# A decoder layer with 16 heads of 8: the two heads of a pair on two partition halves in the cross-attention steps

## What was changed

In cross steps a head of a pair has its own half of the partitions: rows 0 to 47 (first head) or 64 to 111 (second head) hold the three parts, followed by the row that meets the mask and the row for the maximum. A score product of a beat is now one head with all 256 keys, in two products of 256 columns; the maximum product of a beat is the other head of its pair, with all 256 queries. The products of a beat alternate: score, maximum, score, maximum. The other TensorE work of a step stands behind beats 2, 6, 11 and 14. The loads of a cross unit and its constant rows follow the new layout. Local steps keep their layout; where a local step makes the maxima of a cross unit, two at a time, their halves alternate too.

```diff
 class Cross:
-    QK, PV_B, OT, VM, OX, PV_A, Y = 2, 2, 6, 7, 10, 12, 14
+    QK, PV_B, OT, VM, OX, PV_A, Y = 2, 2, 6, 6, 11, 11, 14
...
-        QT = sb("QT", [P, SLOTS, 2, PAIRS, S], BF16)
-        KT = sb("KT", [P, SLOTS, PAIRS, S], BF16)
+        QK = sb("QK", [P, SLOTS, 3, PAIRS, S], BF16)
+        QT, KT = QK[:, :, 0:2], QK[:, :, 2]
...
+                def max_half(n, t):
+
+                    u, k = max_unit(n)
+                    j, pr, s = 1 - k % 2, k // 2, u % SLOTS
+                    r = slice(64 * j, 64 * j + HROWS + 1)
+                    last = nc.tensor.matmul(bank(3 + n % 3)[:, t * S:(t + 1) * S], QK[r, s, 0, pr, t * P:(t + 1) * P],
+                                            QK[r, s, 2, pr, :], start=True, stop=True)
+                    if t == 1:
+                        last.then_inc(m_ps, 1)
+
+                def score_half(i, k, kt):
+                    j, pr, s = k % 2, k // 2, i % SLOTS
+                    r = slice(64 * j, 64 * j + HROWS + 2)
+                    last = nc.tensor.matmul(bank((before(i) + k) % 3)[:, kt * S:(kt + 1) * S],
+                                            QK[r, s, 2, pr, kt * P:(kt + 1) * P], QK[r, s, 0, pr, :], start=True, stop=True)
+                    if kt == 1:
+                        last.then_inc(s_ps, 1)
...
-                    if is_cross(u):
-                        t, pr = k % 2, k // 2
-                        for j in range(2):
-                            last = nc.tensor.matmul(o[:, j * S:(j + 1) * S], QT[r, s, j, pr, t * P:(t + 1) * P],
-                                                    KT[r, s, pr, :], start=True, stop=True)
...
-                    if is_cross(i):
-                        pr, kt = k // 2, k % 2
-                        last = nc.tensor.matmul(o.rearrange("p (j q) -> p j q", j=2), KT[r, s, pr, kt * P:(kt + 1) * P],
-                                                QT[r, s, :, pr, :], start=True, stop=True)
...
+                def cross_beat(i, k):
+
+                    ms = list(max_range(i, k))
+                    score_open(i, k)
+                    score_half(i, k, 0)
+                    for m in ms:
+                        max_open(m)
+                        max_half(m, 0)
+                    score_half(i, k, 1)
+                    for m in ms:
+                        max_half(m, 1)
...
-                                                            probs[:, 8 * half + 2 * r + kt, m * S:(m + 1) * S],
+                                                            probs[:, 8 * half + 2 * r + m, kt * S:(kt + 1) * S],
...
+                    if is_cross(u):
+                        for j in range(2):
+                            sp.dma_start(QK[64 * j:64 * j + HROWS, u % SLOTS, 0:3:2].rearrange("p n r t -> p n (r t)"),
+                                         kept.rearrange("(n s) (c j r) t -> j (s c) n (r t)", n=2, j=2, r=PAIRS)[j]
+                                         ).then_inc(st_in[u % SLOTS], 16)
+                        return
```

More of the change, by code:

```diff
@@ L23 @@
 MASK_ROW, MAX_ROW = ROWS, ROWS + 1
+HROWS = ROWS // 2
+ONE_TWICE = 1.0 + 0x3F80 / 2.0 ** 23
 WINDOWS = (0, 0, W, 2 * W)
@@ L115, in decoder_kernel @@
         eps = sb("eps", [P, TPB])
-        ones_row = sb("ones_row", [2, 512], BF16)
-        zero_row = sb("zero_row", [1, 512], BF16)
+        ones_row = sb("ones_row", [1, PAIRS * S], BF16)
         mask_r = sb("mask_r", [1, B * S], BF16)
@@ L206, in stack_in @@
         def stack_in(u):
-            return 16 * sum(4 if is_cross(e) else 3 for e in range(u % SLOTS, u + 1, SLOTS))
+            return 16 * sum(5 if B <= e < B + SLOTS else 3 for e in range(u % SLOTS, u + 1, SLOTS))
         Q_READY, CONST_ALL = 1, 3
@@ L275, in max_late_scores @@
                     return last
+                def max_half(n, t):
[13 more added lines that the diff above has]
+                        last.then_inc(s_ps, 1)
                 def max_unit_mms(n):
                     u, k = max_unit(n)
+                    max_open(n)
+                    if is_cross(u):
+                        for t in range(2):
+                            max_half(n, t)
+                        return
                     o, s = bank(3 + n % 3), u % SLOTS
                     r = slice(0, ROWS + 1)
-                    max_open(n)
-                    if is_cross(u):
-                        t, pr = k % 2, k // 2
-                        for j in range(2):
-                            last = nc.tensor.matmul(o[:, j * S:(j + 1) * S], QT[r, s, j, pr, t * P:(t + 1) * P],
-                                                    KT[r, s, pr, :], start=True, stop=True)
-                    elif k < 4:
+                    if k < 4:
                         nc.tensor.matmul(o, identb[:], causal[:].unsqueeze(1).to_broadcast([P, 4, P]),
@@ L306, in max_late_pair, with score_open @@
                         max_late_scores(m).then_inc(m_ps, 1)
-                def scores(i, k):
+                def score_open(i, k):
                     n = before(i) + k
-                    o, s = bank(n % 3), i % SLOTS
-                    r = slice(0, ROWS + 2)
                     if k == 0:
@@ L315, in scores @@
                         pe.wait_ge(s_exp, n - 2)
-                    if is_cross(i):
-                        pr, kt = k // 2, k % 2
-                        last = nc.tensor.matmul(o.rearrange("p (j q) -> p j q", j=2), KT[r, s, pr, kt * P:(kt + 1) * P],
-                                                QT[r, s, :, pr, :], start=True, stop=True)
[L320 to L332, removed]
+                def scores(i, k):
+                    o, s = bank((before(i) + k) % 3), i % SLOTS
+                    r = slice(0, ROWS + 2)
+                    score_open(i, k)
+                    c = k // 2
+                    on_pe = k % 2 == 0
+                    if on_pe:
+                        nc.tensor.matmul(o.rearrange("p (h q) -> p h q", q=W), identb[:],
+                                         tri_k[:, min(c, 1), :].unsqueeze(1).to_broadcast([P, 8, W]),
+                                         start=True, stop=False, skip_group_check=True)
+                    for x in range(4):
+                        pr = 4 * (k % 2) + x
+                        last = nc.tensor.matmul(o[:, x * P:(x + 1) * P].rearrange("p (j q) -> p j q", j=2),
+                                                KT[r, s, pr, WINDOWS[c]:WINDOWS[c] + P],
+                                                QT[r, s, :, pr, W * c:W * (c + 1)],
+                                                start=not on_pe, stop=(not on_pe or x == 3), skip_group_check=True)
                     last.then_inc(s_ps, 1)
@@ L340, in late_pair @@
                     return len(ns) == 2 and ns[1] < 8 * B and ns[0] % 8 in (4, 6)
+                def cross_beat(i, k):
+                    ms = list(max_range(i, k))
+                    score_open(i, k)
+                    score_half(i, k, 0)
[5 more added lines that the diff above has]
+                        max_half(m, 1)
                 def beat(i, k):
+                    if is_cross(i):
+                        cross_beat(i, k)
+                        return
                     scores(i, k)
@@ L348, in beat @@
                         return
-                    for m in max_range(i, k):
+                    ms = list(max_range(i, k))
+                    if len(ms) == 2 and is_cross(max_unit(ms[0])[0]):
+                        for m in ms:
+                            max_open(m)
+                        for t in range(2):
+                            for m in ms:
+                                max_half(m, t)
+                        return
+                    for m in ms:
                         max_unit_mms(m)
@@ L701, in row @@
                     act.wait_ge(mT_sb, u + 1)
-                    act.dma_start(QT[MAX_ROW:MAX_ROW + 1, u % SLOTS].rearrange("p j r t -> p (j r) t"),
-                                  mT[:, u % 2, :]).then_inc(m_row[u % 2], 16)
+                    if is_cross(u):
+                        dst = QK[HROWS + 1:P:64, u % SLOTS, 0]
+                    else:
+                        dst = QT[MAX_ROW:MAX_ROW + 1, u % SLOTS].rearrange("p j r t -> p (j r) t")
+                    act.dma_start(dst, mT[:, u % 2, :]).then_inc(m_row[u % 2], 16)
                 act.dma_start(wp[:, 0:2, :].rearrange("p n d -> p (n d)"), wpack[:, 0:2 * D]).then_inc(w_in, 16)
                 act.dma_start(wp[:, 2:4, :].rearrange("p n d -> p (n d)"), wpack[:, 2 * D:4 * D]).then_inc(wv_in, 16)
[L707 to L711, removed]
+                act.wait_ge(s_const, 1)
+                act.dma_start(KT[MAX_ROW:MAX_ROW + 1].rearrange("p s r t -> p s (r t)"),
+                              ones_row[:].unsqueeze(1).to_broadcast([1, SLOTS, PAIRS * S])).then_inc(rows_in, 16)
+                act.wait_ge(s_dc, Q_READY)
+                act.dma_start(KT[MASK_ROW:MASK_ROW + 1].rearrange("p s r t -> p s (r t)"),
```

(20 more changed lines are left out.)

## The computation

```python
x = x + local_attn(layernorm(x))               # windows of 64, previous and own chunk
x = x + cross_attn(layernorm(x), ctx, ctx, mask)
x = x + ffn(layernorm(x))                      # ternary weights, 8-bit activations, conv of 3, silu

# cross_attn, for each of 8 sequences and 16 heads
scores = einsum('bnlh,bnph->bnlp', q, k) / sqrt(8)      # 256 x 256
attn = softmax(where(mask, scores, -1e8), axis=-1)
out = einsum('bnlp,bnph->bnlh', attn, v)                # then Wo and a bias
```

## Where the time went without the edit

| | before |
|---|---|
| time, median of 2 runs | 305.45 us (304.41 to 306.49) |
| the profiled execution: time, span | 304.36 us, 302.6 us |
| TensorE matmul busy | 278.4 us (92%) |
| VectorE busy | 221.9 us (73%) |
| ScalarE busy | 165.9 us (55%) |
| GpSimd busy | 142.2 us (47%) |
| share of TensorE in the chain that ended last | 66% |
| granted TensorE clock, mean | 0.976 |

### One profiled run, no edit

One profiled execution on the slowest core, in us unless ns is written; L12 is line 12 of the kernel. 1 busy time (PEld: TensorE's weight loads), 2 busy tenths in 40 slices (PEclk: granted clock), 3 DMA queues, 4 the chain that ended last, 5 costly groups with the idle time before them and its releaser, 6 DMA issues.

```text
span 302.6 us, 8593 instructions
## 1 busy us (share of the span) xinstructions
PE 278.4 (92%) x3311; PEld 180.3 (60%) x3311; DVE 221.9 (73%) x558; ACT 165.9 (55%) x333; POOL 142.2 (47%) x219
## 2 busy tenths in 40 slices
PE   5588979999899999999999999999989998999993
PEld 2455667887777877775666565555545454554551
DVE  7858656767756689887877787878663379998774
ACT  2541345555564545667767667668677832333322
POOL 7786988295594764949575400000063423330000
PEclk9959899999999999999999999999999999999997
DMA  6677567768765654444254400000000000000001
GB/s 184 190 207 215 159 177 214 229 188 250 205 173 170 196 161 135 121 118 132 85 160 123 138 3 1 3 1 3 0 3 2 1 1 9 20 17 27 20 17 35
DMA packets 34583, 30.97 MB, mean 102 GB/s; under 512 B 3020, under 2 KB 30572, under 8 KB 34416
## 3 DMA queue, kind: packets, MB, share of 16 engines
q1 hardware_dynamic: 33672, 29.99, 34.2%
q10 hardware_dynamic: 872, 0.44, 0.5%
HBM read 16.53 MB, written 13.63 MB: 100 GB/s over the span
## 4 chain that ended last, share of the span: by engine, by line
PE 66%; DVE 13%; issue 5%; POOL 4%; ACT 4%; SPq 3%; DMA 3%; ACTq 1%; DVEq 0%; POOLq 0%
PE ps L368 10%; PE ps L318 8%; PE ps L285 7%; PE ps L433 7%; PE ps L381 6%; PE ps L329 4%; DMA stack_parts<-low 3%; PE ps L408 2%; PE ps L271 2%; DVE negm L806 2%; ACT probs L633 2%; PE ps L392 2%; PE ps L324 2%; DVE probs L886 2%; DVE hm L873 2%
## 5 line engine op out<-in xcount | busy, mean ns | idle before, releaser
L806 DVE TENSOR_REDUCE negm<-ps 128x2 bf16<-128x512 f32 (+1 forms) x192 | 122.9, 690 | 47.8 <-PE ps L285 20.5
L633 ACT ACTIVATE probs<-ps 128x512 f32<-128x512 f32 x192 | 103.9, 610 | 32.8 <-PE ps L329 19.0
L318 PE MATMUL ps<-QT,KT 98*128 98x512 bf16 x128 | 47.5, 382 | 4.2 <-ACT probs L633 4.0
L285 PE MATMUL ps<-KT,QT 97*128 97x256 bf16 x256 | 47.7, 272 | 0.7 <-DVE negm L806 0.2
L433 PE MATMUL ps<-tapw,xqT 128*128 128x512 f32 x96 | 44.1, 592 | 0.0
L285 PEld LDWEIGHTS ps<-KT,QT 97*128 97x128 bf16 x256 | 23.7, 98 | 15.4 <-DVE negm L806 3.3
L1049 POOL TENSOR_TENSOR ve<-mv,eps 128x2 f32<-128x2 f32 x8 | 1.6, 197 | 64.1 <-DVE mv L843 64.1
L368 PE MATMUL ps<-probs,V 128*32 128x256 f32 x512 | 30.9, 382 | 0.7 <-ACT probs L633 0.7
L671 ACT ACTIVATE probs<-ps 128x512 f32<-128x512 f32 x16 | 9.6, 598 | 33.2 <-PE ps L433 31.0
L433 PEld LDWEIGHTS ps<-tapw,xqT 128*128 128x128 f32 x96 | 18.2, 190 | 15.0 <-issue 14.3
L329 PE MATMUL ps<-QT,KT 98*128 98x128 bf16 x256 | 23.1, 219 | 0.0
(11 more groups left out here) (135 smaller groups left out, 505.9 us busy)
## 6 DMA issues: line engine op xcount, KB each, us to landing
stack_parts<-high SPq DMA_DIRECT2D x32, 192.0 KB, 3.0
QT<-stack_parts SPq DMA_DIRECT2D x32, 192.0 KB
KT<-stack_parts SPq DMA_DIRECT2D x16, 384.0 KB
stack_parts<-mid SPq DMA_DIRECT2D x32, 128.0 KB, 2.9
stack_parts<-low SPq DMA_DIRECT2D x16, 128.0 KB, 3.1
CT<-in_ctx_t_dram SPq DMA_DIRECT2D x1, 1024.0 KB, 6.8
out_dram<-probs SPq DMA_DIRECT2D x16, 64.0 KB, 1.5
tapw<-in_taps_dram SPq DMA_DIRECT2D x1, 768.0 KB, 7.0
```

The source lines that it names most:

```text
L285: last = nc.tensor.matmul(o[:, j * S:(j + 1) * S], QT[r, s, j, pr, t * P:(t + 1) * P], KT[r, s, pr, :], start=True, stop=True)
L318: last = nc.tensor.matmul(o.rearrange("p (j q) -> p j q", j=2), KT[r, s, pr, kt * P:(kt + 1) * P], QT[r, s, :, pr, :], start=True, stop=True)
L633: nc.scalar.activation(probs[:, k, :], bank(n % 3), ACT.Exp, scale=SCALE).then_inc(s_exp, 1)
L806: nc.vector.tensor_reduce(dst, src, AX.X, ALU.max, negate=True).then_inc(m_max, 1)
```

## On the chip

The edit cost 3.3% of the run time.

The kernel became slower: 313.88 us (median of 11 runs, 312.69 to 317.14) against 304.56 us before (median of 10). The ratio is 1.0327, 95% interval 1.0272 to 1.0382. The profiled execution took 314.21 us, its span is 312.5 us. Medians are of all runs; ratios leave out executions that were disturbed, so the two can differ by some tenths of a per cent.

The account below looks back on a forecast made before the run. TensorE was taken as the limit where the change acts, VectorE after it. Six cross steps at 1.4 us less save 8.4 us: 305.45 - 8.4 = 297 us, range 291 to 304.

Parts of the forecast that it names:

- the two halves work at the same time: Cross steps: score and maximum products on different partition halves overlap; a beat falls from 0.44 to about 0.22 us, by halving.
- the other work may stand at four beats as well as at six: Other TensorE work of a cross step: the sum to 297 us has no term for its new places.
- VectorE would then be the limit, idle only 0.6 us twice a step: Cross steps: TensorE's step falls to about 10.2 us, VectorE limits with 11.1 us, idling about 0.6 us twice a step.
- The forecast step: A cross step with full maxima, units 8 to 13: about 12.3 us, 1.4 less than 13.73; six steps give 8.4 us.
- up to three maxima, 1.9 us of work, in store: VectorE, with three banks: at most 1.9 us in store, against 1.86 us of group products and a 0.41 us gap.
- loads and stores stay off the path: Whole kernel: loads and stores stay off the path; the sum has no time for them.
- the last two steps, with nothing to pair, stay as they were: Last two cross steps: few or no maxima to pair with, so no gain counted; only six steps gain.
- The way to the other side: Cross steps: halves don't overlap, 0.41 us gaps at two more places in eight steps, 6.6 us more, 312 us; slower 0.06.

## Afterwards

### Why the prediction was wrong

The prediction was 297 us, a gain of 8.4 us; the kernel got 9.3 us slower. The main cause is a part of the change that the prediction gave no price: moving the other TensorE work of a cross step from six beats to four. With it put back at six beats, and the rest of the change kept, the kernel took 307.1 us in place of 313.9. The 2.6 us that its trace is still longer than the one before are a gain of 3.55 us in cross steps 8 to 13 against a loss of 4.86 in the local steps 5 to 7 and 1.36 in the last two cross steps and the feed-forward block.

Steps are counted from 0, and the cross steps are 8 to 15. A group is the run of products of probabilities times values for half a unit; a step has two.

**That the two halves work at the same time, so that a beat falls from 0.44 to 0.22 us: right.** In the kernel after, the six score halves of three beats start within 0.56 us, with six maximum halves beside them. With the maxima put on the half of the scores, so that the products of one beat could not overlap (those of neighbouring beats still did), the kernel took 321.9 us.

**That the other work may stand at four beats as well as at six: wrong, and the main cause of the result.** The sum gave the new places no price at all. Put back at six beats, with everything else of the change kept, the kernel took 307.1 us, a ratio to before of 1.0088 in place of 1.0327: 6.7 of the 9.3 us. The four places alone, in the kernel before, took 307.7 us (ratio 1.0134). Clean cross steps, without projections of queries and keys for later units and at full clock, show both parts of the change:

| us per step | six places | four places |
|---|---|---|
| scores and maxima one after the other (kernel before, and it with new places) | 13.73 | 14.08 |
| scores and maxima on two halves | 13.06 | 13.71 |

The overlap takes 0.67 us off a step at six places; the four places give 0.65 of it back. In the three steps 8 to 10, which are not clean, they cost 5.6 us (46.16 us against 40.55 with six places), and two groups at half the clock are 2.8 us of it (3.15 and 3.38 us in place of 1.86). The clock is not what makes the difference between the two kernels: in the three executions of the kernel after with the highest mean granted clock (0.983 and 0.984) it still took 312.7 to 312.9 us, while with six places, at 0.972 to 0.990, no run took more than 309.2. Which of the moved pieces of work costs most was not tried.

**That VectorE would then be the limit, idle only 0.6 us twice a step: the term of the sum that was too small.** The forecast step was VectorE's 11.1 us of work and 1.2 us of waits, 12.3 us. In steps 11 to 13 of the kernel after it waited 8.0 us for maximum products in six waits, 1.33 us each, hardly less than before (8.2 us, 1.37 each; the 2.00 us from which the prediction started is one long wait of step 10). With six places it was 6.8 us, 1.13 each, and the step 13.06 us. So even with six places the six steps 8 to 13 gained 3.55 us and not 8.4.

The prediction let VectorE have up to three maxima, 1.9 us of work, in store when a group begins. But scores and maxima alternate, and three score banks hold three beats. TensorE fills them in 0.7 us and then waits for ScalarE; while it stands it makes no maxima either, and VectorE uses up its store. In one step of the kernel after, VectorE had 0.6 us of work left when the closing group began, and stood for 1.75 us behind it. This wait of TensorE, in front of beat 10, is the longest, 1.25 us for its products (1.5 us for their weight loads): ScalarE copies the maxima, issues their transfer and copies the values there before it frees a bank, and beat 10 has to come before the group at 11. No engine is the limit throughout; they take turns. Over the three steps TensorE's products stood for ScalarE and VectorE 1.4 us before, 6.4 after and 3.7 with six places. The Trainium skill, "TensorEngine Tiling (Array Packing)", section "PSUM Bottleneck", warns that tiling speeds up TensorE but not the emptying of PSUM. The trace agrees: the exponentials still take 0.51 us each (2.56 for five; before, 2.60 for five) and the maxima 0.63 (1.90 for three; before, 3.87 for six).

**That loads and stores stay off the path: wrong by the traces, with the reason only in part settled.** In local steps 5 to 7, before the cross steps begin, the kernel after loses 4.4 us. The chain of the kernel after shows where (start, duration, what; L420 is the group of a local step; "issue" is time in which TensorE waited for nothing that the profile shows):

```profile
93.43 0.58 PE ps L420 x32
94.02 2.17 issue
96.19 0.65 PE ps L420 x32
...
98.18 0.43 PE ps L340
...
102.62 0.22 PE ps L340
```

TensorE stops for 2.17 us in the middle of the group that opens local step 5 (0.59 us at the same place before), then runs on at half speed until about 101 us (L340 takes 0.43 us, later 0.22); the two are some 3.2 us. The other 1.25 us are in the two local steps that make cross maxima.

What TensorE waits for can be read from the packets of the queue that the profile calls "instruction". Ahead of this place each trace has one packet of 16 KB in it. Times are from the start of the group before, the closing one of local step 4:

| run | packet starts, us | packet ends, us | stop, us |
|---|---|---|---|
| before, with longer loads | 0.59 | 1.68 | none |
| after, with six places and shorter loads | 0.92 | 2.00 | none |
| before, with four places | 0.93 | 2.33 | 0.05 |
| before | 2.08 | 3.03 | 0.59 |
| after | 2.73 | 4.32 | 2.17 |
| after, with six places | 3.32 | 4.88 | 2.60 |
| after, with six places and plain local maxima | 3.77 | 5.25 | 3.15 |

The later the packet, the longer the stop, nearly one for one, and in the five traces with a stop TensorE goes on 1.3 to 1.6 us after the packet's end. This fits TensorE standing there until its next instructions have come. Why the packet comes late is not shown. In the kernel after the transfers of data are 97% busy during the stop, with stores that stand in the queue behind the load of a cross unit. Each such load now fills one half of the partitions, and it is slower. The transfers in 2 us around such a load by itself, first before, then after:

```profile
DMA packets 154, 0.50 MB, mean 250 GB/s; under 512 B 32, under 2 KB 32, under 8 KB 154
```

```profile
DMA packets 88, 0.32 MB, mean 162 GB/s; under 512 B 9, under 2 KB 9, under 8 KB 88
```

The run with the maxima on the half of the scores has the same loads and does not stop there, though its packet ended at 3.79 us; but ahead of the same group TensorE waited 1.72 us for the transfer of the maxima, which was issued 0.7 us after such a load and took 6.32 us, where the median of such transfers before is 1.8 us:

```profile
89.46 6.32 DMA QK<-mT
```

So with these loads a transfer was on the path in this run. With a third of each load left out (and six places) the stop was gone from the trace and the median fell from 307.1 to 304.9 us; with 360 KB more for each cross unit the kernel before took 1.06% longer (0.59 to 1.53%), but its one trace shows no stop. Both traces are of the fastest run of their kernel. Even the kernel with six places and the shorter loads is not faster than before (ratio 1.0030, 0.9989 to 1.0071). The Trainium skill, "SBUF — State Buffer", section "Door 1: The DMA port swizzle", says that partitions 0 to 63 reach only half of the ports that transfers use, and 64 to 127 the other half. The rates agree in direction, 162 and 195 GB/s after against 229 to 283 before; no run here shows that the ports are the reason.

**That the last two steps, with nothing to pair, stay as they were: wrong by 2.1 us.** With six places they and the feed-forward block still took 1.4 us more than before, and the four places alone, in the kernel before, took 1.8 us more there. Why was not tried.

**The way to the other side named 312 us, near the time but for another reason:** it needed halves that do not overlap. The gaps at changes between half and whole products are there, 0.17 to 0.41 us, but over steps 11 to 13 the idle time that the profile lists there as "issue" grew by about 0.7 us in all.

### What to carry to other kernels

A faster producer in front of a ring of three buffers, as TensorE here in front of its three banks, gained 0.67 us a step or nothing, depending on where its other work stood. Ask, for each block of other work, which consumer must have freed which buffer before it, and count the work in store when that block begins, not the sum of a step. Moving work into fewer, longer blocks is a change with a price of its own, and it should be measured apart from the one that makes the beats faster. When operands move to other partitions, price their loads again, even when the bytes are the same.

### What the hardware showed unexpectedly

- Two groups of the same 32 products took 3.15 and 3.38 us in steps 9 and 10 and 1.86 us in steps 11 to 13; the granted clock was 0.88 over 160 to 170 us, 0.83 over 170 to 180 us and 1.00 from 180 us on, so TensorE was at the lower of its two levels, 1.2 GHz, for a part of that stretch. Ahead of both slow groups TensorE's weight loads had waited 1.5 us and then 0.4 us for ScalarE. The same waits stand in steps 11 to 13, where the clock stayed up; what tells the two apart is open.
- A load of the same 768 KB went at 162 and 195 GB/s, in two stretches of 2 us, into one half of the partitions after the other, and at 229 to 283 GB/s, in three such stretches, into rows over both halves.
- TensorE stopped in the middle of a group of products, with no semaphore to wait for, for 2.17 us in the kernel after, 2.60 us with six places, 3.15 us with six places and plain local maxima, 0.59 us before, and not at all in the traces with shorter loads or, in the kernel before, with longer ones. It went on 1.3 to 1.6 us after the end of a 16 KB packet of the instruction queue.
- With the score and maximum products of a beat on the same half, two score halves still started almost together, and then two maximum halves 0.12 us later. So products of neighbouring beats must have run side by side on the two halves, though others stand between them in the program.
